# Attention and FFN on eight cores: denominators from sums of four groups, and the lower rows' scores moved to a group's first two slots

**Profiler page.** The page is one execution under the profiler, slowest core; times in us unless marked ns, Lnnn a source line. Parts: engine busy times, 40 slices in busy tenths (PEclk is TensorE's granted clock), DMA queues, the critical chain, the costliest instruction groups (busy, mean ns, idle before and its releaser), DMA issues.

```text
span 958.9 us, 34807 instructions; the slowest of 8 cores (953.5 to 959.6 us)
## 1 busy us (share of the span) xinstructions
PE 903.5 (94%) x13684; PEld 569.3 (59%) x13684; DVE 709.4 (74%) x1013; ACT 660.7 (69%) x777; POOL 27.3 (3%) x54
## 2 busy tenths in 40 slices
PE   1998988987899999999999999999999999999997
PEld 1446655665666666666668666666776665444443
DVE  3769988988677878877777787787777787632587
ACT  1668866876687777888887777778888875044332
POOL 0000000000000000000000000000000000100500
PEclk9999999999999999999999999999999999999999
DMA  8589877554111121102011211211111111542784
GB/s 199 156 231 265 268 241 218 200 186 168 35 36 47 46 47 46 47 25 68 25 47 35 58 47 46 47 47 38 33 36 46 47 46 46 154 133 66 208 319 153
DMA packets 30716, 100.85 MB, mean 105 GB/s; under 512 B 3680, under 2 KB 3680, under 8 KB 30304
## 3 DMA queue, kind: packets, MB, share of 16 engines
q1 hardware_dynamic: 20800, 75.56, 24.9%
q0 software_dynamic: 5152, 14.68, 7.3%
q10 hardware_dynamic: 4608, 8.39, 2.3%
HBM read 96.52 MB, written 8.39 MB: 109 GB/s over the span
## 4 chain that ended last, share of the span: by engine, by line
PE 80%; DVE 8%; issue 6%; DMA 4%; ACT 1%; DVEq 0%; SPq 0%; ACTq 0%
PE PS L377 41%; PE PS L368 15%; PE PS L534 10%; PE PS L509 10%; DMA arena<-xP 3%; DVE arena L816 2%; DMA arena<-w1b 2%; PE PS L555 1%; DVE arena L838 1%; PE PS L467 1%; DVE arena L853 1%; ACT arena L682 1%; PE PS L429 1%; DVE arena L756 1%; DVE arena L843 1%
## 5 line engine op out<-in xcount | busy, mean ns | idle before, releaser
L377 PE MATMUL PS<-arena 64*64 64x512 bf16 x8128 | 694.5, 378 | 11.5 <-DVE arena L779 3.0
L682 ACT ACTIVATE arena<-PS 128x1024 bf16<-128x1024 f32 x512 | 518.4, 1023 | 147.4 <-PE PS L509 136.5
L377 PEld LDWEIGHTS PS<-arena 64*64 64x64 bf16 x8128 | 406.2, 107 | 158.8 <-issue 38.9
L509 PE MATMUL PS<-arena 64*64 64x512 bf16 x2048 | 316.4, 379 | 8.4 <-DVE arena L787 4.5
L534 PE MATMUL PS<-arena 64*64 64x512 bf16 x2048 | 315.7, 378 | 5.6 <-DVE arena L843 2.7
L853 DVE TENSOR_TENSOR arena<-arena 128x1024 bf16<-128x1024 bf16 x256 | 175.4, 685 | 51.0 <-ACT arena L682 50.4
L509 PEld LDWEIGHTS PS<-arena 64*64 64x64 bf16 x2048 | 127.2, 107 | 46.7 <-issue 17.3
L534 PEld LDWEIGHTS PS<-arena 64*64 64x64 bf16 x2048 | 127.6, 107 | 44.1 <-issue 13.2
L368 PE MATMUL PS<-arena 128*128 128x512 bf16 x656 | 147.8, 379 | 0.0
L368 PEld LDWEIGHTS PS<-arena 128*128 128x128 bf16 x656 | 64.0, 98 | 77.8 <-issue 0.8
L859 DVE TENSOR_TENSOR arena<-arena 128x1024 bf16<-128x1024 bf16 x128 | 88.6, 692 | 13.4
(11 more groups left out here) (48 smaller groups left out, 358.1 us busy)
## 6 DMA issues: line engine op xcount, KB each, us to landing
arena<-w1b SPq DMA_DIRECT2D x16, 1024.0 KB, 7.6
arena<-w2b SPq DMA_DIRECT2D x16, 1024.0 KB, 6.6
arena<-w1b SPq DMA_DIRECT2D x32, 512.0 KB, 3.7
arena<-w2b SPq DMA_DIRECT2D x32, 512.0 KB, 3.5
arena<-xP SPq DMA_DIRECT2D x16, 512.0 KB, 4.7
arena<-xT POOLq DMA_DIRECT2D x32, 256.0 KB, 8.4
outT<-arena ACTq DMA_DIRECT2D x32, 256.0 KB, 3.1
arena<-wvb POOLq DMA_DIRECT2D x2, 1024.0 KB, 15.7
```

Source lines behind the costliest of these rows:

```text
L377: mm = e.matmul(bank(BANK[u])[64 * m:64 * m + 64, :], stationary[c][rows, 64 * m:64 * m + 64], moving[c][rows, :], start=(r == 0 and c == ...
L509: mm = e.matmul(bank(2 * r + k)[64 * m:64 * m + 64, :], kb[hp % 2][rows, col:col + 64], rhs, start=True, stop=True, tile_position=(64 * r, ...
L682: e.activation(out=pt[g % PR].rearrange("p (k h c) -> p k h c", k=2, h=2)[:, :, r, :], in_=PS[:, 1024 * r:1024 * r + 1024].rearrange("p (k ...
```

**Old kernel.**

| | before |
|---|---|
| median of 3 runs | 962.15 us (960.65 to 962.84) |
| profiled execution: its time, the span of the core on the page | 961.55 us, 958.9 us |
| TensorE busy | 903.5 us (94%) |
| VectorE busy | 709.4 us (74%) |
| ScalarE busy | 660.7 us (69%) |
| den matmuls (L555) | 496 |
| pair sums (L859) | 128, mean 692 ns |
| chain that ended last | PE 80%, DVE 8%, issue 6%, DMA 4% |

**Computes.**

```python
xn = layernorm(x)                                    # x: 8 x 2048 x 1024
q, k, v = (xn @ W.T for W in (Wq, Wk, Wv))           # 16 heads of 64
attn = softmax(q @ k.T * 64 ** -0.5 * pmask)         # pmask: 1, or sigmoid(w) between palaces
s = attn @ v
W1q, W2q = quantize(W1), quantize(W2)                # clip(round(W / (mean |W| + 1e-5)), -1, 1)
g = silu(relu(xn @ W1q.T + b1) @ W2q.T + b2)         # 1024 -> 4096 -> 1024
out = x + s * g
```

**Modification.** The sums of pairs are added once more, into sums of four groups, so that a den unit has two slots instead of four. The lower rows do the scores of group w-1 in the first two slots of iteration w and P V of group w-2 two slots after the upper rows' scores; before, they did P V of w-2 and then scores of w. ScalarE accordingly takes the lower exp of g-1, the upper exp of g, and only then the units that leave PSUM on it and the logarithm of a denominator; the reciprocal moves one iteration on. VectorE's additions come behind the unit's eviction, the sum of four and the numerators. F1 units in slots 2 of 8 leave on VectorE; quantization blocks and magnitude sums of the second half leave the iterations that are multiples of 8.

```diff
@@ -27,7 +27,7 @@
 
 XR = 4
 PR = 3
-AR = 6
+AR = 3
 QR = 4
 SR = 3
 GR = 3
@@ -103,7 +103,7 @@
 for _g in range(NGR):
     if SLOT[_g] is not None and SLOT[_g][0] == "V":
         ON_ACT.add(SLOT[_g])
-    if SLOT[_g] is not None and SLOT[_g][0] == "F1" and _g % 8 != 1 and (_g < THR_AT[1] or SLOT[_g][3] % 2 == 1):
+    if SLOT[_g] is not None and SLOT[_g][0] == "F1" and _g % 8 not in (1, 2) and (_g < THR_AT[1] or SLOT[_g][3] % 2 == 1):
         ON_ACT.add(SLOT[_g])
 EV_AT = {}
 _n = [0, 0]
@@ -115,32 +115,32 @@
 for _i in range(2 * NGAM):
     GAM_AT.setdefault((5 * _i) // 8, []).append(_i)
 for _i in range(2 * NGAM):
-    GAM_AT.setdefault(21 + (9 * _i) // 8, []).append(2 * NGAM + _i)
+    _g = 21 + (9 * _i) // 8
+    GAM_AT.setdefault(_g + (_g % 8 == 0), []).append(2 * NGAM + _i)
 NQZ = len(FFN) // 4
 
 
 def below_at(g):
 
+    return block_at(g, 1)
+
+
+def above_at(g):
+
+    return block_at(g, 3)
+
+
+def block_at(g, part):
     if g in (THR_AT[0] + 2, THR_AT[0] + 4):
         return (g - THR_AT[0]) // 2 - 1
-    return below_after(SLOT[g - 2]) if g >= 2 else None
-
-
-def below_after(u):
-    if u in F_OF and F_OF[u] % 4 == 1 and F_OF[u] // 4 + 2 < NQZ:
-        return F_OF[u] // 4 + 2
-    return None
-
-
-def above_at(g):
-
-    if g in (THR_AT[0] + 2, THR_AT[0] + 4):
-        return (g - THR_AT[0]) // 2 - 1
-    return above_after(SLOT[g - 2]) if g >= 2 else None
-
-
-def above_after(u):
-    if u in F_OF and F_OF[u] % 4 == 3 and F_OF[u] // 4 + 2 < NQZ:
+    if g < 2 or g % 8 == 0:
+        return None
+    n = block_after(SLOT[g - 2], part)
+    return block_after(SLOT[g - 3], part) if n is None and g % 8 == 1 else n
+
+
+def block_after(u, part):
+    if u in F_OF and F_OF[u] % 4 == part and F_OF[u] // 4 + 2 < NQZ:
         return F_OF[u] // 4 + 2
     return None
 
@@ -152,8 +152,8 @@
     if below_at(_g) is not None:
         STAGE.append(("qz", below_at(_g)))
 for _u in TAIL:
-    if below_after(_u) is not None:
-        STAGE.append(("qz", below_after(_u)))
+    if block_after(_u, 1) is not None:
+        STAGE.append(("qz", block_after(_u, 1)))
 assert len(STAGE) == 2 * NGAM + NQZ
 assert [g for g in range(NGR + 2) if below_at(g) == 8][0] > THR_AT[1] + 2
 
@@ -202,8 +202,8 @@
     o += 4096 * PR
     aq = [at(o + 2048 * i, 1024, BF16) for i in range(AR)]
     o += 2048 * AR
-    odd = at(o, 1024, BF16)
-    o += 2048
+    odd, even = at(o, 1024, BF16), at(o + 2048, 1024, BF16)
+    o += 4096
     wq = at(o, 1024, BF16)
     wk = at(o + 2048, 1024, BF16)
     o += 4096
@@ -295,7 +295,7 @@
 
     v_c, v_sg, v_st, v_mv, v_xh = sem("v_c"), sem("v_sg"), sem("v_st"), sem("v_mv"), sem("v_xh")
     v_u, v_n, v_s, v_t = sem("v_u"), sem("v_n"), sem("v_s"), sem("v_t")
-    v_f = sem("v_f")
+    v_f, v_q = sem("v_f"), sem("v_q")
     v_gam, v_gs, v_thr, v_lt, v_qz = sem("v_gam"), sem("v_gs"), sem("v_thr"), sem("v_lt"), sem("v_qz")
     v_cb, v_o = sem("v_cb"), sem("v_o")
 
@@ -547,29 +547,29 @@
             rows = slice(64 * r, 64 * r + 64)
             if r == 0:
                 wait_for_bank(u)
-                e.wait_ge(v_f, 4 * itp + 4)
+                e.wait_ge(v_q, 2 * itp + 2)
             else:
                 e.wait_ge(p_hu, UPPER[u] + 1)
-            for k in range(4):
+            for k in range(2):
                 for hh in range(2):
                     mm = e.matmul(bank(BANK[u])[64 * hh:64 * hh + 64, :], ones[rows, :],
-                                  aq[(4 * itp + k) % AR][rows, 512 * hh:512 * hh + 512],
-                                  start=(r == 0 and k == 0), stop=(r == 1 and k == 3), tile_position=(64 * r, 64 * hh))
-                if k == 3:
+                                  aq[(2 * itp + k) % AR][rows, 512 * hh:512 * hh + 512],
+                                  start=(r == 0 and k == 0), stop=(r == 1 and k == 1), tile_position=(64 * r, 64 * hh))
+                if k == 1:
                     mm.then_inc(p_d if r == 1 else p_hu, 1)
-                yield k == 3
+                yield k == 1
 
         def last_den(k):
 
-            n = 4 * (NITP - 1) + k
+            n = 2 * (NITP - 1) + k
             if k == 0:
                 e.wait_ge(v_n, NITP)
-                e.wait_ge(v_f, n + 4)
+                e.wait_ge(v_q, n + 2)
             for q in range(4):
                 mm = e.matmul(bank(4)[32 * q:32 * q + 32, :], ones[:, 0:32],
                               aq[n % AR][:, 512 * (q // 2):512 * (q // 2) + 512],
-                              start=(k == 0), stop=(k == 3), tile_position=(0, 32 * q))
-            if k == 3:
+                              start=(k == 0), stop=(k == 1), tile_position=(0, 32 * q))
+            if k == 1:
                 mm.then_inc(p_d, 1)
 
         def upper(w):
@@ -583,15 +583,15 @@
                 if SLOT[w] is not None:
                     yield from unit_half(0, SLOT[w])
 
-        def lower_attention(w):
+        def lower_scores(w):
+
+            if 1 <= w <= NGR:
+                yield from scores(1, w - 1)
+
+        def lower_pv(w):
 
             if w >= 2:
                 yield from pv(1, w - 2)
-            else:
-                yield False
-                yield False
-            if w < NGR:
-                yield from scores(1, w)
 
         def lower_ring():
 
@@ -610,19 +610,22 @@
         inside = False
         now = 0
         for w in range(NGR + 2):
-            first = 4 if den_at(w) is not None else 0
+            first = 2 if den_at(w) is not None else 0
             if w in THR_AT:
                 ended.append(now)
-            up, low, p = upper(w), lower_attention(w), 0
+            up, low, p = upper(w), lower_scores(w), 0
             while True:
                 end = next(up, None)
-                if end is None and p >= first + 10:
+                if end is None and p >= first + 8:
                     break
                 if end:
                     ended.append(now)
 
 
-                if first + 6 <= p < first + 10:
+
+                if p == first + 6:
+                    low = lower_pv(w)
+                if p < 2 or first + 6 <= p < first + 8:
                     next(low, None)
                 elif inside or (taken < len(ended) and now > ended[taken] + 2):
                     inside = not next(ring)
@@ -708,14 +711,15 @@
                              bias=b1r[:, qi * FCQ + fc:qi * FCQ + fc + 1]).then_inc(a_u, 1)
 
         for g in range(NGR + 2):
+            if 1 <= g <= NGR:
+                exps(1, g - 1)
+            if g < NGR:
+                exps(0, g)
             if g >= 2 and SLOT[g - 2] in ON_ACT:
                 out_of_psum(SLOT[g - 2])
             if g >= 11 and g % 8 == 3:
                 ln_den(g // 8 - 1)
-            if g < NGR:
-                exps(0, g)
-                exps(1, g)
-            if g >= 11 and g % 8 == 3:
+            if g >= 12 and g % 8 == 4:
                 recip(g // 8 - 1)
         ln_den(NITP - 1)
         recip(NITP - 1)
@@ -844,19 +848,33 @@
 
         def tile_sum(g):
 
-            n = g // 2
+            m = g // 4
             e.wait_ge(a_exp, 2 * g + 2)
-            if g % 2 == 0 and n >= AR:
-                e.wait_ge(p_d, (n - AR) // 4 + 1)
-            if g % 2 == 1 and g >= 3:
-                e.wait_ge(v_f, n)
-            e.tensor_tensor(out=(odd if g % 2 else aq[n % AR])[:], in0=pt[g % PR][:, 0:1024],
-                            in1=pt[g % PR][:, 1024:2048], op=ALU.add).then_inc(v_t, 1)
-
-        def four_sum(n):
-
+            if g % 4 == 0:
+                out = aq[m % AR]
+                if m >= AR:
+                    e.wait_ge(p_d, (m - AR) // 2 + 1)
+            elif g % 4 == 2:
+                out = even
+                if m >= 1:
+                    e.wait_ge(v_q, m)
+            else:
+                out = odd
+                if g >= 3:
+                    e.wait_ge(v_f, g // 2)
+            e.tensor_tensor(out=out[:], in0=pt[g % PR][:, 0:1024], in1=pt[g % PR][:, 1024:2048],
+                            op=ALU.add).then_inc(v_t, 1)
+
+        def two_sum(n):
+
+            to = even if n % 2 else aq[n // 2 % AR]
             e.wait_ge(v_t, 2 * n + 2)
-            e.tensor_tensor(out=aq[n % AR][:], in0=aq[n % AR][:], in1=odd[:], op=ALU.add).then_inc(v_f, 1)
+            e.tensor_tensor(out=to[:], in0=to[:], in1=odd[:], op=ALU.add).then_inc(v_f, 1)
+
+        def four_sum(m):
+
+            e.wait_ge(v_f, 2 * m + 2)
+            e.tensor_tensor(out=aq[m % AR][:], in0=aq[m % AR][:], in1=even[:], op=ALU.add).then_inc(v_q, 1)
 
         def attended(itp):
             hp, qs = itp // TS, itp % TS
@@ -902,14 +920,16 @@
                 out_of_psum(("THR", THR_AT.index(g - 2)))
             if g >= 2 and SLOT[g - 2] is not None and SLOT[g - 2] not in ON_ACT:
                 out_of_psum(SLOT[g - 2])
-            if 1 <= g <= NGR:
-                tile_sum(g - 1)
-            if 2 <= g <= NGR and g % 2 == 0:
-                four_sum(g // 2 - 1)
+            if g >= 5 and g % 4 == 1:
+                four_sum(g // 4 - 1)
```

(12 more changed lines are left out.)

**Predicted.** The prediction took mid-attention to be bound by TensorE's slots (busy 197.9 of 200 us); -10.8 + 6.3 + 2.2 = -2.3 us gave 959.8 us, range 950.5 to 968.

**After the run.** The edit cost 5.7% of the run time.

The changed kernel takes a median of 1015.49 us (1012.86 to 1025.05) against 962.33 us: 1.057 times the time of before, 95% interval 1.050 to 1.064, 53 us slower, far outside the range. The page of its profiled execution (1014.38 us; span 1012.5 us): busy time by engine, the clock, and groups of instructions.

A forecast was written before the change was run, and what follows sets the result against it.

The forecast's parts named there:

- Each den unit loses two slots, so 10.8 us go.: Mid-attention: some 25 of 31 den units lie where TensorE sets the pace; 25 x 2 x 0.217 = 10.8 us saved.
- ScalarE's eviction behind two exponentials: 2.1 us, three times late, 6.3 us.: Group 8i+2's unit waits some 2.1 us for group 8i's bank; groups 136, 200 and 232 cost 6.3 us.
- a few early ones: Early groups struck by the same ScalarE eviction stall, besides the three late ones; no time charged in the sum.
- In mid-attention VectorE has room: Mid-attention: VectorE, busy 153.2 of 200 us, can take its share of 64 additions of 0.69 us, 44 us in all.
- 2.2 us for the additions: First 56 groups: some 11 us of added VectorE work mostly fits into gaps and behind TensorE's waits; 2.2 us charged.
- The lower rows finish units two slots earlier, which may take away waits.: Lower rows finishing units earlier may remove some present bank waits, taking the time towards 951 us.
- The way to end slower that I had named: VectorE paces early groups outright: all 11 us and early stalls added, less 2.5 us of den slots; about 968 us.

The follow-up runs named there:

- the den part alone: The kernel before with sums of four groups and den units of two slots, everything else as before: 990.40 us, 1.030 times before.

**Why the prediction was wrong.**

**What the kernel lost.** I predicted 2.3 us less (10.8 us of den slots won, 6.3 us of late ScalarE evictions and 2.2 us of additions paid); it took 53 us more. The main cause is that TensorE waits for PSUM banks round the den unit, the matmuls that sum a tile's exponentials over partitions. A tile has 8 groups, and the den stands at the start of group 8i+2 (i counts tiles; "the unit of group 8i" is the filler unit issued in that group). Units and dens go round three banks; the unit behind a den needs the bank of the unit two groups back, whose eviction is in the iteration just running. Count as a stall what the step from one matmul start to the next exceeds a slot of 0.217 us. In groups 64 to 247, where 25.8 us were lost, the stalls rose from 11.7 to 44.3 us, 40.1 us of them at the den, the P V behind it and the next two units (10.7 before). Both halves of the change make them. The kernel before with sums of four and den units of two slots alone took 28 us more; the changed kernel with sums of pairs and dens of four slots, so with the new order alone, took 38 us more. Together they cost 53, less than the sum, which fits that both lengthen one wait.

**"Each den unit loses two slots, so 10.8 us go."** This step failed first. I priced a slot by its length on a busy TensorE. But the stretch from the den to the next unit was already ended by an eviction, mostly on VectorE, with a stall of 0.2 to 0.56 us at that unit in 17 of 23 den iterations before the change. The den's slots were cover for it. With two slots per den taken out and nothing else changed, the stretch in the iteration compared stayed at 2.33 us (2.32 before). The unit after that got a new wait (13.2 us in groups 64 to 247, 3.2 before), since the lower rows had done two slots less by then and freed its bank later. The kernel took 975.1 us, 12.5 us longer. The rest of the den part's 28 us came with the additions and their place in VectorE's order.

**"ScalarE's eviction behind two exponentials: 2.1 us, three times late, 6.3 us."** The mechanism was right, and so was its size: 2.04, 2.10 and 2.10 us in groups 138, 202 and 234. The count was too small. The den takes a bank itself, from the unit of group 8i-1, also evicted behind the exponentials; in nine den iterations it waited 0.8 to 1.0 us, 8.1 us in groups 64 to 247, and I had followed only the unit. Before group 64 waits for ScalarE's evictions made another 17.9 us, which I had called "a few early ones" and left out of the sum. All of TensorE's idle time put down to evictions on ScalarE is 28.2 us, against 0.9 us before. Moving the F1 units in question to VectorE took the kernel with the new order alone from 1000.0 to 991.0 us only, since the same bank was then late on VectorE.

**"In mid-attention VectorE has room", and 2.2 us for the additions.** The room was there, but the price was too low: with the 64 additions cut to 8 of 1024 columns the changed kernel still took 1007.1 us, 8 us less, and the stalls at the unit behind the den did not move (25.3 against 25.5 us). What I missed is VectorE's order. It is idle a fifth of the time, but at the den it has an eviction, the sum of four, the numerators, an addition and often a block of 1.28 us in a row, and the eviction that TensorE needs comes last. In the changed kernel the unit's wait was 0.5 to 1.35 us where VectorE evicts. With the den part alone P V also waited for the numerators, behind the sum of four: 12.5 us in groups 64 to 247, against 2.5 us with the short dens and no additions.

**"The lower rows finish units two slots earlier, which may take away waits."** It did in one place: the wait at the unit of group 8i+3, 13.2 us with short dens in the old order (groups 64 to 247), is 3.4 us in the changed kernel. That is small beside what the new order costs.

**The early groups.** 27 of the 53 us are lost by group 64. The way to end slower that I had named, VectorE pacing these groups outright, is not what happened: from 180 to 210 us VectorE was busy 23.9 us against 28.2 before. Most of what shows is the same kind of wait. Leaving out slots at half clock, TensorE's stalls at units rose from 6.9 to 23.8 us before group 64, 11.8 of them at the unit behind the den (0.6 before). Those at the scores, which wait for Q's eviction on VectorE, rose from 11.6 to 14.8. The granted clock fell too. At 271.25 us it went to its lower level, 1.2 GHz, while TensorE stood 1.95 us for an eviction, soon after a wait of 1.33 us, and it stayed there for 17.1 us; the mean was 0.54 of full from 270 to 285 us, where TensorE ran 86 matmuls. At that level a slot took 0.43 us. Up to 300 us the profiled core had 41.0 us at half clock, against 10.2 us in that of before, so by this doubling at most half of the 30.7 us between them, 15 us, is lost to the clock itself (an estimate). With the den part alone the kernel was 6.6 us late at group 64, with the new order alone 19.7 us; how much of this is clock and how much waits was not split by a run.

**What stays open.** In groups 64 to 247 the stalls and the saved slots explain 22.6 of 25.8 us; 3.2 us stay open. Of the new order's 38 us, no run separates the lower rows' order, ScalarE's, VectorE's and the moved blocks; only the 9 us for the F1 units on ScalarE were measured.

**How the profile said so.** The Trainium skill (Perfetto Trace Analysis, Optimization Strategy) reads the same gap repeating on the engine that should be saturated as a sign that there may not be enough PSUM for the next tile. The trace agrees: before the change the gap of 0.2 to 0.56 us stood at the unit behind 17 of 23 dens, small enough to be lost in a TensorE that is busy 99% of the stretch.

**What to carry to other kernels.**

Before counting removed work as time, find what ends the stretch that it lies in: if the next instruction already waits there for a buffer, the work was cover, and taking it out moves only the wait. In a ring of few buffers an eviction's place in its engine's order can matter more than the engine's load; follow each buffer from its last write through that queue to its next user, for every kind of user, and put the eviction that is asked for first ahead of the bulk work (no run here tried this last step).

**What the runs showed that I had not expected.**

Removing 62 slots of matmuls and nothing else made the kernel slower by 1.4% (1.1 to 1.7%). The clock fell in a stall that another engine made: where VectorE's magnitude sums end, the two groups 56 and 57 took 17.6 us instead of 10.4, with 17.1 us in one piece at half clock, most of them in these groups.
